# Two tables of attention factors issued behind the stores of normalised tokens

## The edit

The two issues move from in front of the weights to behind the second store. The sizes, the semaphore and the readers stay.

```diff
             sp.dma_start(rest_sb[:], rest).then_inc(rest_in, 16)
-            sp.dma_start(fold_sb[:], fold).then_inc(fold_in, 16)
-            sp.dma_start(mend_sb[:], mend).then_inc(fold_in, 16)
             sp.dma_start(panels[:], weights).then_inc(weights_in, 16)
             for tiles in (slice(0, TILES // 2), slice(TILES // 2, TILES)):
                 for b in range(tiles.start // QT, tiles.stop // QT):
                     sp.wait_ge(xn_scaled[b], QT)
                 sp.dma_start(xn_scr.rearrange("(p t) d -> p t d", t=TILES)[:, tiles, :], xn[:, tiles, :]).then_inc(xn_out, 16)
+            sp.dma_start(fold_sb[:], fold).then_inc(fold_in, 16)
+            sp.dma_start(mend_sb[:], mend).then_inc(fold_in, 16)
```

## What the kernel has to compute

```python
xn = _layernorm(x, axis=-1)
x = x + attn(xn, ...) + moe(xn, ...)          # both on the normalised tokens

# attn: scores = (q @ k) * scale, then
decay = jnp.exp(-LAMBDA_DECAY * TIME_STEP * jnp.abs(idx[:, None] - idx[None, :]))
scores = scores * decay[None, None, :, :]
attn = jax.nn.softmax(scores, axis=-1)

# moe: top 2 of 8 experts by the router's logits
for e in range(E):
    cw = jnp.sum(topk_w * (topk_idx == e), axis=-1)
    y = jax.nn.gelu(x @ W1[e].T + b1[e], approximate=False) @ W2[e].T + b2[e]
    out = out + cw[:, None] * y
```

## Where the time went without the edit

| what | value |
|---|---|
| median of three timed runs | 241.37 us (241.28 to 241.71) |
| span of the profiled execution, first to last instruction | 239.3 us |
| busy share of the span: PE, ACT, POOL, DVE | 91%, 82%, 78%, 73% |
| transfer of the weights: 4,624 KB, issue to landing | 19.2 us |
| transfer of `fold`: 768 KB, issue to landing | 7.5 us |
| transfer of `mend`: 256 KB, issue to landing | 8.7 us |
| a store of normalised tokens: 512 KB, median of two | 8.5 us |
| the first gather's transfer in the chain that ended last | 2.95 us from 26.61 us |

### One profiled run, no edit

How to read it: one execution, slowest core, us unless ns; L and a number is a source line. 1 busy time by engine, 2 the same in 40 slices (tenths; PEclk the granted TensorE clock), 3 DMA queues, 4 the chain that set the end, 5 groups by cost and what they waited for, 6 DMA issues and landing times.

```text
span 239.3 us, 4978 instructions
## 1 busy us (share of the span) xinstructions
PE 218.7 (91%) x1656; PEld 118.8 (50%) x1656; DVE 175.7 (73%) x408; ACT 195.5 (82%) x372; POOL 187.6 (78%) x201
## 2 busy tenths in 40 slices
PE   8989699999999999998999899999998999999971
PEld 3945579998999999984321111111111132131211
DVE  1778757868888687785667868677788786878653
ACT  2496789866666666678999899999999999999950
POOL 7660488898888766895999999999899999999700
PEclk9979999999999999999999999999999999999997
DMA  6998015681337746614960136611466001001011
GB/s 189 458 409 370 32 42 198 226 300 50 86 96 216 180 120 150 172 48 130 266 146 22 32 102 182 170 51 29 118 191 161 27 0 48 0 0 48 1 44 51
DMA packets 18765, 30.88 MB, mean 129 GB/s; under 512 B 3104, under 2 KB 15296, under 8 KB 18480
## 3 DMA queue, kind: packets, MB, share of 16 engines
q1 hardware_dynamic: 16128, 25.61, 32.8%
q0 software_dynamic: 2272, 4.66, 8.3%
q10 hardware_dynamic: 336, 0.25, 0.4%
HBM read 13.27 MB, written 4.65 MB: 75 GB/s over the span
## 4 chain that ended last, share of the span: by engine, by line
PE 50%; ACT 23%; issue 9%; DVE 9%; DMA 5%; POOL 2%; SPq 0%; POOLq 0%; DVEq 0%
ACT shared L1062 23%; PE ps L780 13%; PE ps L769 13%; PE ps L863 8%; PE ps L837 5%; DMA shared<-xn_scr,source_i 3%; DVE ps L1324 2%; PE ps L758 2%; DMA x_sb<-x_tiles 2%; DVE qT_sb L1341 2%; PE ps L874 2%; PE ps L680 1%; PE ps L700 1%; POOL x_sb L354 1%; PE ps L635 1%
## 5 line engine op out<-in xcount | busy, mean ns | idle before, releaser
L1062 ACT ACTIVATE shared<-ps 128x1024 f32<-128x1024 f32 x128 | 119.0, 1077 | 3.3 <-DVE ps L1324 2.9
L1324 DVE TENSOR_TENSOR ps<-ps,mend_sb 128x256 f32<-128x256 f32 (+1 forms) x128 | 69.5, 561 | 29.2 <-PE ps L837 27.5
L863 PE MATMUL ps<-shared,v_sb 128*18 128x512 f32 x512 | 67.4, 598 | 0.6 <-ACT shared L1062 0.6
L409 POOL DMA_INDIRECT shared<-xn_scr,source_i x39 | 48.1, 1234 | 23.2 <-DVE source_i L1163 10.2
L1025 ACT ACTIVATE shared<-ps,shared 128x128 f32<-128x128 f32 x156 | 44.5, 368 | 19.2 <-PE ps L769 18.2
L837 PE MATMUL ps<-stacked 64*128 64x512 bf16 x256 | 49.2, 386 | 8.8 <-ACT shared L1062 4.0
L837 PEld LDWEIGHTS ps<-stacked 64*128 64x128 bf16 x256 | 12.2, 93 | 77.3 <-ACT shared L1062 72.0
L1181 DVE COPY shared<-panels 128x1156 f32 x37 | 33.1, 898 | 12.2 <-DVE y_rows L1247 8.4
L769 PE MATMUL ps<-shared 128*128 128x128 f32 x312 | 41.4, 276 | 0.5 <-issue 0.5
L780 PE MATMUL ps<-shared 128*128 128x128 f32 x312 | 41.5, 276 | 0.0
L769 PEld LDWEIGHTS ps<-shared 128*128 128x128 f32 x312 | 38.2, 192 | 1.8 <-issue 1.2
(11 more groups left out here) (182 smaller groups left out, 242.0 us busy)
## 6 DMA issues: line engine op xcount, KB each, us to landing
panels<-weights SPq DMA_DIRECT2D x1, 4624.0 KB, 19.2
stacked<-parts SPq DMA_DIRECT2D x36, 128.0 KB, 3.4
stacked<-early SPq DMA_DIRECT2D x36, 128.0 KB
stacked<-stacked SPq DMA_DIRECT2D x4, 768.0 KB
y_scr<-y_rows SPq DMA_DIRECT2D x19, 128.0 KB
x_sb<-x_tiles SPq DMA_DIRECT2D x4, 256.0 KB, 4.7
xn_scr<-x_sb SPq DMA_DIRECT2D x2, 512.0 KB, 8.5
panels<-x_tiles SPq DMA_DIRECT2D x1, 1024.0 KB
```

Of the source, the lines that this page charges most:

```text
L409: nc.gpsimd.indirect_dma_start(x_rows[:, i % X_SLOTS, :], None, xn_scr, bass.IndirectOffsetOnAxis(ap=source_i[:, i:i + 1], axis=0)).then_i ...
L863: last = nc.tensor.matmul(ps[32 * g:32 * g + 2 * VW, out_bank(round), :], v_flat[:, at:at + 2 * VW], probs_fast[:, duo % DUO_SLOTS, g // 2 ...
L1062: nc.scalar.activation(probs_fast[:, duo % DUO_SLOTS, couple, :, :], ps[:, score_bank(n):score_bank(n) + 2, :], ACT.Exp).then_inc(fast_pro ...
L1324: nc.vector.tensor_tensor(both, both, mend_sb[:, mends].unsqueeze(1).to_broadcast([P, 2, mends.stop - mends.start]), ALU.mult).then_inc(fa ...
```

## Expected

The prediction took an instruction chain up to the list of source rows, not the transfers, to bound the first 26 us. Gain 0 from earlier weights and stores and cost 0 from later tables summed to 0: 241.3 us, range 240.6 to 242.1.

## Timing with the edit

The edit hardly moved the run time (-0.36%).

The changed kernel takes 240.93 us (median, 240.65 to 241.23) against 241.63 us for the kernel before beside it: ratio 0.9964, 95% interval 0.9951 to 0.9978, a gain of 0.70 us by the medians. The likeliest case forecast was 241.3 us and no change.

A forecast was written before the change was run, and what follows sets the result against it.

The forecast's parts named there:

- likeliest case: Whole kernel: no change, 241.3 us; a time within 0.2% of the kernel before was given chance 0.62.
- had landed with about 0.6 us to spare: Stores before GpSimd's first gather at 26.61 us: VectorE's source list ended the wait, so landing them earlier gains 0.
- way to a faster end: First gather really waits for the second store, landing within a microsecond of it: at most 0.5 us, 240.9 us.
- The weights landed 2.6 us earlier: Weights, landed at 23.4 us and first read at 28.44: about 2.5 us earlier, into slack, gain 0.
- The tables cost nothing at the end of the order: Tables behind the second store: landed by about 26 us, first read at 32.95, some 7 us of slack, cost 0.
- tables still landing: Strongest way to a slower end: first gather's transfer of 2.95 us stretched by up to 1 us, end at 242.3 us.

## Looking back

### Why the prediction was wrong about the path, though the time lay in its range

- **The main cause.** The two tables, 1,024 KB, no longer stand ahead of the two stores of normalised tokens in SyncE's order, so the second store lands at 23.4 us and not at 25.7. GpSimd's first gather of these tokens needs that store and the list of source rows. Behind the store it starts 0.87 us after the landing at the earliest, behind the list 0.29 us after it. In five traces with the stores late, landed at 25.60 to 25.88 us (two of the kernel before, three of kernels with other orders of these transfers), the gather started between 26.48 and 26.75 us, although the list was ready at 25.55 to 26.30. With early stores it starts 0.29 us behind the list, at 25.77 and 26.21 us in the two traces of the change. Turned round: with a copy of 1,024 KB more ahead of the stores the gather started at 29.15 us and the kernel took 244.99 us (ratio 1.0150), while the same bytes behind the stores gave 1.0027 (0.9999 to 1.0056).

- **The step that failed.** The prediction said that the stores "had landed with about 0.6 us to spare", and so counted a gain of 0 for landing them earlier. As a lead over the list that is right: the second store landed at 25.74 us, the list was ready at 26.30. It was no slack, because GpSimd starts later behind the landing than behind the list. With 0.87 us from the landing and 0.29 us from the list, the two came to 26.61 and 26.59 us in that trace: a tie. The profile named the list; the gap of 0.32 us behind it, against 0.29 in each of five traces with early stores (two of the change, three with a part of the weights moved behind the stores instead), fits the store. In executions whose list is earlier, the store decides clearly. So the likeliest case, a time within 0.2% of the kernel before, did not come. The prediction's way to a faster end, that the gather really waits for the store, is what happened; a gain of over 0.2% had been given a chance of 0.21. That its time, 240.9 us, meets the measured 240.93 is partly luck: it was 241.4 us less a gain of at most 0.5, while the kernel before took 241.63 us beside the changed one, so that the medians differ by 0.70.

- **How much it brings.** It depends on when the list is ready, and that differs from execution to execution, from 25.48 to 26.49 us over these ten traces. Over the five traces with the stores at 25.60 to 25.88 us the gather starts at 26.61 us on average, over the five with early stores at 26.32. The rows that it fetches arrive at 29.45 and 29.30 us on average, since the transfer takes 2.79 to 2.85 us where the store clearly decides and 2.92 to 3.09 where the list does. So the traces show 0.15 to 0.3 us on average, with lists that were 0.12 us later in the traces with early stores. Timed were 0.36% (0.22 to 0.49), 0.70 us by the medians, and in a second measurement 0.32% (0.10 to 0.54). Whether all of it is this wait can't be said from one trace per kernel: the cause is shown, its share of the 0.70 us is open.

- **Why the list differs.** The granted clock of TensorE has a part in it: in the kernel before it was 0.68 and then 0.50 (the lower level, 1.2 of 2.4 GHz) from 14 to 18 us, behind a stretch in which TensorE was busy 1.22 of 2.00 us, and the list came at 26.30 us, so that early stores could have brought next to nothing. In the kernel with the copy behind the stores it stayed at 1.00 there, the list came at 25.55 us, and the late store put the gather off by 0.7 us. Three traces with the lower clock there had their lists at 26.30 to 26.49 us, five with 1.00 at 25.55 to 26.02, so the clock is not the whole. In the first trace of the change the lower clock came earlier, 0.50 from 12 to 14 us, and the list at 25.48 us: no run shows that the change made this list early.

- **What did not bring it.** The weights landed 2.6 us earlier, about as forecast, and this brings no gain: with the weights early and the tables between them and the stores the kernel took 1.0028 of the time (1.0005 to 1.0050). The tables' place alone shows no gain either: with the tables last and a copy of 896 KB that holds the stores back, the ratio is 1.0010 (0.9987 to 1.0033) while the change beside it had 0.9968. A gain so small that a cost of the copy itself could hide it isn't excluded. With the tables left in front and only one expert's weights moved behind the stores, two measurements gave 0.9988 (0.9967 to 1.0010) and 0.9977 (0.9959 to 0.9996): the gain by another road, with its size uncertain.

- **What was right.** The tables cost nothing at the end of the order: they land at 24.8 and 26.1 us, and their first reader comes at 32.13 us. The prediction feared that tables still landing would stretch the transfer of the first gather, 2.95 us in the kernel before, by up to 1 us. In the two traces of the change it took 2.95 and 3.09 us.

- **The order in the queue.** The second store took 7.5 us from issue to landing with 1,024 KB of tables ahead, 5.0 us without them, and 9.5 us with tables and a copy. The Trainium skill, DMA: Bandwidth & Descriptors, section "Queues, rings and completion order", says that each DMA engine takes the descriptors of a ring in order; these three numbers agree.

- **What the gather's row holds.** In the changed kernel the row of the first gather is 1.34 us long from 25.77 us, while its transfer ends at 28.72 us. The Trainium skill, Perfetto Trace Analysis, section "DMA Instruction — SWDGE (GPSIMD)", says that such a row ends when the descriptors are written and not when the data is there; the trace agrees in that the data come 1.6 us after the row's end.

### What to carry to other kernels

When an engine waits for a transfer and for another engine at once, compare when each would let it start, not when each is done: here 0.87 us follow a landing and 0.29 us a result of VectorE, and a lead of 0.6 us was no slack. A releaser followed by an unusually long "issue" in the chain (0.65 to 0.80 us where others have 0.29) is the mark of another wait that ended last. In one queue, order transfers by the moment at which their readers need them, and behind a wait put what is read last.

### What the runs showed of the hardware

In the six traces whose stores land at 25.6 us or later GpSimd starts the first gather 0.87 us after the landing of the store, and in the five whose stores land earlier 0.29 us after VectorE's result. The two waits differ in more than their source. The wait for the store is an instruction of its own in front of the gather: in the kernel with a copy of 1,024 KB issued behind the stores it was passed at 25.73 us, 0.04 us after the landing, and the gather began 0.83 us later. The wait for the list stands on the gather itself. No run exchanged the two waits, so which of these differences makes the longer time is open, and so is what fills it. The row of the first gather tells the cases apart as well: 1.21 us long in the five traces in which the store clearly set the start, 1.34 to 1.35 us in the five in which the list did, and 1.32 us in the tie of the kernel before.

A stretch at half clock behind the first gather cost the changed kernel little. Its stretches after the gather (us, busy time per engine, granted clock, DMA share, GB/s):

```profile
28.00:30.00 2.00, 1.23 (x3) 0.72 (x4) 0.51 (x1) 1.26 (x3) 1.39 (x3) 0.76 0.16 47
30.00:32.00 2.00, 2.00 (x8) 1.48 (x8) 0.69 (x1) 0.93 (x1) 1.70 (x2) 0.50 0.23 66
```

The kernel before had 1.00 in both. Still, 82.8 us lie between the first gather and the first exponential after, and 82.6 before; over all eleven traces it is 82.2 to 82.9 us. So the rest follows the start of the first gather at a nearly fixed distance, though its spread of 0.7 us is as wide as the gain.
